# New instruction orders on four engines, and a PSUM bank out of all eight for each result

### What does this kernel compute?

```python
x = x + _layernorm(_L0_attn_ref(_layernorm(x, axis=-1), ...), axis=-1)   # softmax attention, 16 heads of 64
x = x + _layernorm(_L0_ffn_ref(_layernorm(x, axis=-1), ...), axis=-1)    # 1 shared + 8 experts of 256, top 2
x = x + _layernorm(_L1_attn_ref(_layernorm(x, axis=-1), ...), axis=-1)   # gated linear attention, 16 heads of 8
x = x + _layernorm(_L1_ffn_ref(_layernorm(x, axis=-1), ...), axis=-1)    # 1 shared (128) + 16 experts of 64, top 2

# _L0_attn_ref
attn = jax.nn.softmax(jnp.einsum('bhid,bhjd->bhij', q, k) * SCALE, axis=-1)
out = jnp.einsum('bhij,bhjd->bhid', attn, v)
# _L0_ffn_ref
h = jax.nn.silu(jnp.einsum('btd,edh->beth', x, ew1)) * jnp.einsum('btd,edh->beth', x, ew2)
eout = jnp.einsum('beth,ehd->betd', h, ew3)
```

### What does the change do?

The steps are the same, and so are their helpers, but for two added waits. The lists of all four engines are put in other orders, and `HOMES` now names a bank for nearly every result:

```diff
-HOMES = {("y", 3, 1): 7, ("back", 4, 0): 5, ("logit", 1, 0): 5, ("logit", 1, 1): 5, ("gT", 1, 1): 5,
-         ("out", 1): 7}
+OVER_RAW = ((3, 6, 9, 9), (4, 7, 9, 9))
+HOMES = {("y", 3, 1): 7, ("back", 4, 0): 3, ("logit", 1, 0): 0, ("logit", 1, 1): 1, ("gT", 1, 1): 2,
+         ("out", 1): 5, ("y", 0, 0): 4, ("qk", 0): 0, ("qk", 2): 4, ("y", 0, 1): 2, ("qk", 3): 5, ("fold",): 2,
...
             def h_hi(m):
                 act.wait_ge(*h_made(m))
+                if m < W_RING:
+                    act.wait_ge(chunk1_lo_done, OVER_RAW[0][m])
...
                 pool.wait_ge(h_hi_done, m + 1)
-                if m == 2:
-                    pool.wait_ge(chunk1_lo_done, 3 * CHUNKS1)
+                if m < W_RING:
+                    pool.wait_ge(chunk1_lo_done, OVER_RAW[1][m])
```

The buffers `h_w` of the first four groups lie over the memory into which the chunks are loaded, hence these waits. The start of TensorE's list and of ScalarE's list:

```diff
             transpose_y(0, 0)
             project_qk(0)
+            project_qk(1)
             scores(0)
-            project_qk(1)
-            project_v(0, 0)
-            project_v(0, 1)
             scores(1)
             project_qk(2)
+            project_v(0, 0)
+            project_qk(3)
+            project_v(0, 1)
+            transpose_probs(0)
+            scores(2)
...
             qk_hi(0)
+            qk_hi(1)
             split_qk(1, 0)
             split_qk(1, 1)
             exps(0)
-            qk_hi(1)
-            v_copy(0, 0)
             exps(1)
-            split_wo()
-            v_copy(0, 1)
             qk_hi(2)
             exps(2)
+            qk_hi(3)
+            exps(3)
+            v_copy(0, 0)
+            t_copy(0)
+            exps(4)
+            v_copy(0, 1)
```

The end of ScalarE's part in the attention (the last weight chunk stands behind `silus(4)`, and VectorE's pieces of it behind `prod(0)` to `prod(7)`):

```diff
-            split_chunk(7)
-            o_hi(13)
             t_copy(29)
             silus(0)
-            o_hi(14)
+            split_chunk(6)
             t_copy(30)
             t_copy(31)
-            split_chunk(8)
+            silus(1)
+            o_hi(14)
+            split_chunk(7)
             o_hi(15)
-            silus(1)
             gT_hi(0, 0)
             silus(2)
             make_outT(1, 1)
             h_hi(0)
             silus(3)
+            silus(4)
+            split_chunk(8)
+            silus(5)
+            h_hi(1)
```

More of the change, by code:

```diff
@@ L619, in _ @@
             project_qk(0)
+            project_qk(1)
             scores(0)
-            project_qk(1)
-            project_v(0, 0)
-            project_v(0, 1)
             scores(1)
             project_qk(2)
+            project_v(0, 0)
[3 more added lines that the diff above has]
+            scores(2)
+            transpose_probs(1)
+            scores(3)
+            transpose_probs(2)
             project_v(0, 2)
+            project_qk(4)
             project_v(0, 3)
-            transpose_y(0, 1)
@@ L629, in _ @@
[L629 to L634, removed]
             mix(0)
             transpose_probs(3)
-            project_qk(4)
-            scores(3)
+            project_qk(5)
+            transpose_y(0, 1)
             transpose_probs(4)
[L640 to L643, removed]
+            project_qk(6)
@@ L656, in _ @@
+            transpose_probs(9)
             project_qk(8)
             project_out(2)
[L658 to L662, removed]
             project_out(3)
             transpose_probs(10)
+            scores(7)
+            project_qk(9)
+            mix(4)
             transpose_probs(11)
-            mix(4)
             project_qk(10)
             scores(8)
-            project_v(1, 3)
             transpose_probs(12)
-            project_out(4)
+            project_v(1, 1)
@@ L690, in _ @@
             transpose_probs(19)
-            transpose_back(1, 0)
+            scores(12)
+            project_v(1, 2)
             project_qk(13)
             transpose_probs(20)
-            scores(12)
+            transpose_probs(21)
             mix(9)
+            scores(13)
+            transpose_probs(22)
             project_qk(14)
             project_out(8)
-            transpose_probs(21)
-            scores(13)
+            transpose_probs(23)
+            mix(10)
+            transpose_probs(24)
@@ L700, in _ @@
             project_out(9)
-            transpose_probs(22)
-            mix(10)
-            transpose_probs(23)
-            transpose_y(1, 0)
[L705 to L710, removed]
+            transpose_probs(25)
+            project_qk(15)
+            project_v(1, 3)
+            scores(14)
+            mix(11)
+            project_out(10)
+            transpose_y(1, 0)
@@ L711, in _ @@
+            mix(12)
+            scores(15)
             transpose_probs(26)
+            transpose_probs(27)
             route(0, 0)
-            scores(15)
-            transpose_probs(27)
-            mix(12)
             transpose_probs(28)
+            up_b(0)
             project_out(11)
+            mix(13)
+            project_out(12)
+            transpose_probs(29)
+            up_b(1)
             up_a(0)
-            transpose_probs(29)
+            transpose_probs(30)
             up_a(1)
-            mix(13)
@@ L736, in _ @@
             gate_map(1)
-            up_a(3)
             transpose_back(1, 1)
             up_a(4)
-            gate_map(2)
-            up_b(4)
-            down(0)
-            up_a(5)
+            up_b(3)
+            up_a(5)
+            up_a(6)
+            up_b(4)
+            up_b(5)
+            down(0)
+            gate_map(2)
+            up_a(7)
+            up_b(6)
+            up_a(8)
+            transpose_y(1, 1)
+            up_b(7)
+            down(1)
+            up_a(9)
             gate_map(3)
-            up_b(5)
@@ L746, in _ @@
-            up_a(6)
+            route(0, 1)
             gate_map(4)
-            up_b(6)
-            up_a(7)
-            up_b(7)
+            up_a(10)
+            up_b(8)
+            down(2)
+            up_b(9)
             gate_map(5)
-            down(1)
-            down(2)
+            gate_map(6)
+            up_b(10)
+            gate_map(7)
             down(3)
[L755 to L769, removed]
             up_b(11)
             up_a(11)
+            up_a(12)
+            up_a(13)
+            gates_across(0, 1)
+            gate_map(8)
+            down(4)
+            up_b(12)
+            down(5)
             gate_map(10)
-            up_a(12)
+            gate_map(11)
@@ L774, in _ @@
+            down(6)
             down(7)
-            gate_map(11)
             down(8)
-            up_b(12)
+            gate_map(12)
+            up_a(14)
             transpose_back(2, 0)
-            gate_map(12)
-            up_a(13)
             up_b(13)
-            up_a(14)
+            up_a(15)
+            gate_map(13)
+            gate_map(14)
             up_b(14)
-            gate_map(13)
+            up_a(16)
+            up_a(17)
+            gate_map(15)
+            up_b(15)
             down(9)
-            up_a(15)
@@ L1037, in _ @@
             exps(0)
-            qk_hi(1)
-            v_copy(0, 0)
             exps(1)
-            split_wo()
-            v_copy(0, 1)
             qk_hi(2)
             exps(2)
-            v_copy(0, 2)
-            yT_hi(0, 1)
[L1047 to L1064, removed]
+            qk_hi(3)
[4 more added lines that the diff above has]
+            v_copy(0, 1)
+            exps(5)
+            t_copy(1)
+            t_copy(2)
+            exps(6)
+            v_copy(0, 2)
+            qk_hi(4)
+            t_copy(3)
+            qk_hi(5)
+            v_copy(0, 3)
+            o_hi(0)
+            t_copy(4)
+            yT_hi(0, 1)
+            split_wo()
             exps(7)
@@ L1068, in _ @@
             qk_hi(6)
+            v_copy(1, 0)
+            t_copy(5)
+            exps(9)
             t_copy(6)
-            exps(9)
+            t_copy(7)
             exps(10)
-            o_hi(2)
-            t_copy(7)
             qk_hi(7)
             exps(11)
-            split_chunk(1)
-            exps(12)
[L1078 to L1085, removed]
+            t_copy(8)
+            o_hi(2)
+            o_hi(3)
+            split_chunk(0)
+            t_copy(9)
+            qk_hi(8)
+            exps(12)
+            t_copy(10)
             exps(13)
             exps(14)
-            t_copy(10)
-            t_copy(11)
+            qk_hi(9)
             o_hi(4)
             exps(15)
-            v_copy(1, 3)
-            exps(16)
[L1094 to L1100, removed]
+            t_copy(11)
+            qk_hi(10)
+            t_copy(12)
+            split_chunk(1)
+            t_copy(13)
+            v_copy(1, 1)
+            o_hi(5)
+            exps(16)
             exps(17)
-            exps(18)
             t_copy(14)
@@ L1105, in _ @@
             t_copy(15)
+            exps(18)
+            exps(19)
             qk_hi(11)
-            exps(19)
+            o_hi(7)
+            split_chunk(2)
+            fold_take()
+            t_copy(16)
             exps(20)
-            o_hi(7)
-            t_copy(16)
-            split_chunk(4)
+            make_outT(1, 0)
             t_copy(17)
+            exps(21)
```

(191 more changed lines are left out.)

413 lines of the change are left out of this document (190 added, 223 removed), and 19 rows, old and new, of the table HOMES.

### What did one profiled run look like?

The page is one execution under the profiler, slowest core; times in us unless marked ns, Lnnn a source line. Parts: engine busy times, 40 slices in busy tenths (PEclk is TensorE's granted clock), DMA queues, the critical chain, the costliest instruction groups (busy, mean ns, idle before and its releaser), DMA issues.

```text
span 201.4 us, 4112 instructions; the slowest of 8 cores (199.8 to 201.4 us)
## 1 busy us (share of the span) xinstructions
PE 172.4 (86%) x1318; PEld 145.3 (72%) x1318; DVE 144.2 (72%) x444; ACT 133.2 (66%) x339; POOL 113.3 (56%) x148
## 2 busy tenths in 40 slices
PE   0169989999899899999998999996898985999960
PEld 0058767788677677787998999993394974989840
DVE  1369756663576795776997879869778689697963
ACT  2338999999999899999664456481130177599620
POOL 1163938677788659640577559577115145367831
PEclk9999999999999999999999999999999999599996
DMA  5980540303033300300000000000000000000001
GB/s 95 210 315 4 181 177 0 120 0 119 3 117 119 120 0 0 119 1 2 5 0 0 3 0 0 3 0 2 0 3 0 0 3 0 2 2 0 3 0 52
DMA packets 3700, 8.97 MB, mean 45 GB/s; under 512 B 352, under 2 KB 1504, under 8 KB 3680
## 3 DMA queue, kind: packets, MB, share of 16 engines
q1 hardware_dynamic: 3392, 8.39, 13.3%
q10 hardware_dynamic: 288, 0.33, 0.9%
HBM read 8.45 MB, written 0.26 MB: 43 GB/s over the span
## 4 chain that ended last, share of the span: by engine, by line
PE 64%; DVE 11%; ACT 10%; issue 6%; DMA 4%; POOL 2%; POOLq 0%; SPq 0%; ACTq 0%; DVEq 0%
PE bank L114 13%; PE bank L116 11%; PE bank L115 11%; PE bank L468 7%; PE bank L456 6%; PE bank L437 6%; DMA raw<-in_w_qkv 4%; PE bank L604 4%; ACT probs L925 3%; PE bank L596 2%; DVE stats L1452 1%; POOL rstd_branch L1268 1%; ACT pT L939 1%; ACT hw_hi L984 1%; DVE y L1472 1%
## 5 line engine op out<-in xcount | busy, mean ns | idle before, releaser
L1307 POOL TENSOR_TENSOR hw_lo<-h,hw_hi 128x512 fp32r<-128x512 f32 (+1 forms) x28 | 31.5, 1140 | 23.7 <-ACT hw_hi L984 23.6
L1274 POOL TENSOR_SCALAR probs<-probs,inv_sum 128x256 f32<-128x256 f32 x64 | 30.2, 488 | 16.0 <-DVE inv_sum L1587 15.8
L114 PE MATMUL bank<-yT_hi,up_hi 128*128 128x256 f32 x108 | 32.3, 300 | 1.4 <-ACT silu L975 0.9
L925 ACT ACTIVATE probs<-bank,neg_max 128x256 f32<-128x256 f32 x64 | 30.2, 498 | 2.1 <-DVE neg_max L1582 2.1
L116 PE MATMUL bank<-yT_hi,up_lo 128*128 128x256 f32 x108 | 30.8, 286 | 0.0
L115 PE MATMUL bank<-yT_lo,up_hi 128*128 128x256 f32 x108 | 30.8, 286 | 0.0
L1582 DVE TENSOR_REDUCE neg_max<-bank 128x2 f32<-128x512 f32 x32 | 21.5, 683 | 5.3 <-PE bank L437 5.3
L114 PEld LDWEIGHTS bank<-yT_hi,up_hi 128*128 128x128 f32 x108 | 21.3, 197 | 2.3 <-ACT b_part L992 0.9
L115 PEld LDWEIGHTS bank<-yT_lo,up_hi 128*128 128x128 f32 x108 | 21.1, 196 | 0.0
L116 PEld LDWEIGHTS bank<-yT_hi,up_lo 128*128 128x128 f32 x108 | 21.0, 195 | 0.0
L456 PE MATMUL bank<-const,probs 128*128 128x128 f32 x128 | 19.6, 280 | 0.0
(11 more groups left out here) (207 smaller groups left out, 492.3 us busy)
## 6 DMA issues: line engine op xcount, KB each, us to landing
raw<-in_w SPq DMA_DIRECT2D x9, 576.0 KB, 3.9
raw<-in_w_qkv SPq DMA_DIRECT2D x3, 256.0 KB, 8.0
raw<-in_w_qkv SPq DMA_DIRECT2D x1, 512.0 KB, 9.1
raw<-in_w_out SPq DMA_DIRECT2D x1, 512.0 KB, 8.7
small<-in_small SPq DMA_DIRECT2D x1, 431.0 KB, 9.2
const<-in_const SPq DMA_DIRECT2D x1, 269.0 KB, 8.8
x<-in_x SPq DMA_DIRECT2D x2, 128.0 KB, 6.5
raw<-in_w_qkv ACTq DMA_DIRECT2D x1, 256.0 KB, 5.7
```

What stands on the lines that cost most here:

```text
L114: pe.matmul(out, wh, xh, start=start, stop=False)
L925: ins = act.activation(probs[:, u % 4, q * N:(q + 1) * N], at("score", u)[:, q * N:(q + 1) * N], ACT.Exp, bias=neg_max[:, u % 4, q:q + 1], ...
L1274: ins = pool.tensor_scalar(v, v, inv_sum[:, u % 4, q:q + 1], 1.0, ALU.mult, ALU.mult)
L1307: pool.tensor_tensor(h_w[m % W_RING][1][:, cols], h[m % H_RING][:, cols], as32(h_w[m % W_RING][0][:, cols]), ALU.subtract)\
```

### How long did it take before?

| What | Value |
|---|---|
| time, median of 3 (lowest to highest) | 203.75 us (203.46 to 205.11) |
| the profiled execution: its own time, its span on the slowest core | 203.21 us, 201.4 us |
| busy TensorE matmul, weight load | 172.4 us (86%), 145.3 us (72%) |
| busy VectorE, ScalarE, GpSimd | 144.2 us (72%), 133.2 us (66%), 113.3 us (56%) |
| chain that ended last, by engine | PE 64%, DVE 11%, ACT 10%, issue 6%, DMA 4%, POOL 2% |

### Did it help?

The edit saved 2.7% of the run time.

The changed kernel took 198.61 us (median of 4, 197.51 to 199.11), the kernel before 203.72 us beside it: a ratio of 0.973 with a 95% interval of 0.968 to 0.979, or 5.1 us less. Ratios compare fast executions alone (in some others the cores of a die show a lower granted clock and a longer time), so a ratio need not be that of the two medians.

The account below looks back on a forecast made before the run. The prediction took ScalarE and TensorE to be full at once in the attention. Gains of 1.2 (start), 1.1 (split), 0.9 (shape changes) and 0.3 us (banks, later stages) sum to 3.5 us: 200.2 us, range 196.9 to 204.2 us.

Parts of the forecast that it names:

- The start: Start of the attention: exponentials of four heads go ahead of values and the output weights' split; counted 1.2 us less.
- The last chunk's split: ScalarE splits the last weight chunk after the attention, where it has room; counted 1.1 us off a full engine.
- The changes of shape: TensorE in the attention: changes of tile shape fall from 60 to 51; at most 1.9 us, counted as 0.9 us.
- the halving: The tile-shape saving of at most 1.9 us was counted as 0.9 us, as ScalarE is full too.
- Eights and nines: Attention, about 20 to 95 us: busy tenths of ScalarE and TensorE, taken to mean both engines are full at once.
- Banks and the later stages: The eight banks and the stages after the attention: counted 0.3 us together.
- The way to the other side: Experts' third hi copy waits for the last chunk's pieces; TensorE stalls about 2.7 us: 206.4 us; slower by over 1%: 0.14.

### Why was the prediction right, and where it was not?

The prediction said 200.2 us, by a gain in the attention; 198.6 us was measured, and the gain is in the attention (77.9 to 73.2 us, 4.7 of the 5.1 us). The main cause is the new order of the attention's first steps together with an order behind them that keeps what they win: with the first steps alone put back, the attention took 76.0 us, 2.8 of those 4.7 us. The split of the last weight chunk, which left the attention, is worth 1.0 us (74.2 us with it put back). The nine changes of tile shape that fell away are worth about 0.4 us, at 0.05 us each, by two kernels with ten added matmuls of which one has 13 changes more (75.5 and 74.9 us on cores with like clock). Together that is 4.2 us, of which the first counts two of the nine changes again (0.1 us). About 0.6 us is not assigned, and that the parts simply add up is an assumption.

Point by point:

- **The start, counted as 1.2 us, was mis-sized: 2.8 us.** The count took what ScalarE does in the first microseconds. It left out that everything behind hangs on it: with the old start, ScalarE waited 1.5 us for transposed probabilities further on (0.3 us with the new one) and 0.5 us for the first values. It also left out that the term isn't the start's own. Given to the old order, with banks chosen anew, the same start brought the fifth set of exponentials forward by four microseconds and the ninth hardly at all, and the attention stayed at 76.7 against 76.4 us.
- **TensorE's clock had no term, and it is a part of the start's 2.8 us.** In the kernel before, the upper clock level began at 15.7 to 20.0 us, about the end of the first set of exponentials or behind it; in the changed kernel at 11.8 to 15.5 us on seven cores, well ahead of that end. On the eighth it began at 19.4 us, and its attention took 74.4 us against 73.0 to 73.2 us. With the old first steps put back it came late again on all eight cores (15.2 to 19.4 us). Single cores of three kernels with the new first steps, on which the level came between that end and 2.0 us behind it, took 0.6 to 1.3 us more than the cores beside them. By these, as an estimate, 0.6 to 1.3 of the 2.8 us are the clock; no run parts it from the order of ScalarE's list.
- **The last chunk's split, counted as 1.1 us off a full engine, measured 1.0 us,** but only in the new order. In the old order, with only this split and its pieces moved, ScalarE just waited longer (3.1 to 4.4 us) and the attention took 78.1 us. The premise that ScalarE was full failed there.
- **The changes of shape, counted as 0.9 us, measured about 0.4 us.** The price of 0.2 us a change, taken from mean lengths of matmuls, is too high: start to start it is 0.09 us, and in the kernel 0.05 us. So about half of the 0.09 us came back in the length of the stage, as the halving assumed; but its reason, that ScalarE was full as well, is weak, since about 2 us of matmuls added on whole tiles came back nearly in full (1.7 us). The Trainium skill, in "TensorEngine Tiling (Array Packing)", section "Key Properties", states that a change of the tiling mode drains TensorE. The trace agrees: 0.21 us to the next start where the shape changes, 0.12 us where it doesn't.
- **"Eights and nines" were read as full.** In them ScalarE had 3.1 us of gaps, on core 2 five waits, most of them for a TensorE result; after the change 0.5 us. With the short waits that the records cover, some 3.6 of the 4.7 us are waiting that went away, and only 1.05 us is work that left ScalarE. A stage in which two engines hand work to and fro was limited by both at the same time here, and the order won there mostly without taking work from either.
- **Banks and the later stages, 0.3 us.** The later stages did sum to nothing, but out of changes of up to 1.3 us each (the second experts 19.7 to 21.0 us). Freer banks alone took 1.5 us out of the attention of the kernel before, so the term was too small. How much they carry in the new order stays open, as the new orders were not run with the old rule of banks.
- **The way to the other side** was the last chunk holding back the experts (it stands behind the fifth silu, not the sixth), for 206.4 us. In the changed kernel it cost little: the expert stretch is 0.7 us longer. In the kernel before, with this move alone and the three pieces in a row, the loss came as told: the stretch took 3.0 us more, the attention gained nothing, and the time was 206.85 us. What kept it out of the change is probably the order of VectorE's list, which puts products between the pieces; no run shows that alone.

That 3.5 us came as near to the measured 5.1 us as it did is in part luck: the start was counted 1.6 us too small, the changes of shape 0.5 us too large, and the clock not at all.

### What carries over to other kernels?

Where two engines both show nines and feed each other, look for the few places where one of them waits, and ask which result came late; moving the work that feeds that result can win microseconds that no busy share shows. An early start is worth only what the steps behind it keep, so test a new order of the first steps together with the rest and also by putting it back alone. Price a change of state of TensorE by the time from start to start, not by the mean length of a matmul. Before two kernels are compared by the mean of their cores, look at when the clock rose or fell on each core, and compare like cores.

### What did the hardware show that was not expected?

The order of the first steps moved the rise of TensorE's clock. In the kernel before, TensorE did six projection matmuls some 0.21 us apart, the pace of the lower level of 1.2 GHz, then idled 1.5 us ahead of the first scores on every core; the upper level of 2.4 GHz, 0.12 us apart, began at 15.7 to 20.0 us. In the changed kernel it did twelve in a row and idled 0.2 to 0.4 us on seven cores, and the upper level began at 11.8 to 15.5 us; on the eighth it idled 0.7 us, and the level began at 19.4 us. Where a matmul or a step on whole tiles parted the first two scores (two kernels), the level came late (17.2 to 21.0 us) on four of eight cores, with the same 0.2 to 0.3 us of idling on all eight, so what decides it stays open. The clock also fell: with the new first steps in the old order it went to 0.50 for 3.4 or 6.8 us on four cores, from 24.0 to 27.3 us on, and their attention took 77.3 to 78.6 us against 75.8 us on the other four; TensorE had an idle stretch of 1.7 or 1.8 us up to 24.5 to 26.1 us on all eight.

ScalarE's records grow longer while it never pauses. In the changed kernel an exponential of 256 columns is recorded with 0.46 us at 15.0 us of the span and with 0.61 us at 23.3 us, but the next one starts 0.45 and 0.44 us later. The mean over the attention went from 498 to 536 ns on the slowest core while the stage got shorter. So a longer mean is no sign of slower work; the times from start to start are.

VectorE can be held up by GpSimd. With the three pieces of the last chunk in a row in the kernel before, two took 0.56 and 0.55 us and the third 1.63 us, on all eight cores, where a GpSimd subtraction of 1.40 us had begun just before (0.18 us on core 2). The view of that tile, core 2 (shortest, median and longest ns):

```profile
L1550 DVE TENSOR_TENSOR down_lo<-raw,down_hi x3: 551/560/1631, 97.8 to 98.8; 128x384 fp32r<-128x384 f32 x3
```

The Trainium skill, in "SBUF — State Buffer", section "Who interferes with whom", states that a VectorE instruction with two inputs in SBUF contends with a GpSimd instruction that reads SBUF, that the ports they share are an exclusive lock, and that the order of issue decides who blocks. The trace agrees: both have two inputs there, and the piece, issued second, ended 0.4 us after the subtraction.
